# Sixteen attention batches written out where a loop held two of them

### What is the reference?

```python
# causal: 16 heads of 64; plain: 32 heads of 32; rope (cross): 16 heads of 8
qkv = einsum('bnd,ed->bne', xn, w_qkv)            # per batch, per head
sim = einsum('bhid,bhjd->bhij', q * scale, k)     # 128 x 128
attn = softmax(sim, axis=-1)
out = einsum('bhij,bhjd->bhid', attn, v)
x = layernorm(x + out_projection(out))            # each of the three attentions
```

### What was edited?

`bodies`, which all four compute engines of the three attentions use, no longer opens a loop. Every body, from -2 to the last, is emitted with a Python integer for its batch. All awaited values and addresses are then constants, `wait_alone` is one plain wait, and the loop's counter and branch are gone. The data instructions, their order on each engine and the buffers are those of before. The program holds twelve batches of instructions per stage and engine where it held two.

```diff
         def bodies(eng, body):
 
-            for b in range(-2, 2):
-                body(b, b % 2)
-            with eng.Fori(1, NB // 2 - 1) as i:
-                for u in range(2):
-                    body(i * 2 + u, u)
-            for b in range(NB - 2, NB + last_post):
+            for b in range(-2, NB + last_post):
                 body(b, b % 2)
```

### What did one profiled run look like?

How to read it: one execution, slowest core, us unless ns; L and a number is a source line. 1 busy time by engine, 2 the same in 40 slices (tenths; PEclk the granted TensorE clock), 3 DMA queues, 4 the chain that set the end, 5 groups by cost and what they waited for, 6 DMA issues and landing times. The chain is left out here.

```text
span 1358.7 us, 27040 instructions
## 1 busy us (share of the span) xinstructions
PE 977.5 (72%) x8048; PEld 738.5 (54%) x8079; DVE 833.3 (61%) x2193; ACT 710.1 (52%) x2761; POOL 379.6 (28%) x806
## 2 busy tenths in 40 slices
PE   3999999964000002799997799999999968877763
PEld 3777777752000001577775577777777734444453
DVE  4454555547997799634344466666666637787735
ACT  2776776753200000311111689998998827777733
POOL 1133322224400100500000024445445352554500
PEclk9999999996555556699999799999999977999987
DMA  6400000005022300200000000000000000000001
GB/s 154 109 1 0 0 0 0 1 1 68 8 39 41 62 0 0 63 1 1 0 0 0 1 2 1 0 0 0 0 0 0 2 1 1 0 0 0 1 1 31
DMA packets 29851, 20.09 MB, mean 15 GB/s; under 512 B 6961, under 2 KB 28353, under 8 KB 29553
## 3 DMA queue, kind: packets, MB, share of 16 engines
q1 hardware_dynamic: 27648, 17.22, 6.5%
q10 hardware_dynamic: 2144, 2.18, 0.6%
HBM read 15.18 MB, written 4.21 MB: 14 GB/s over the span
## 5 line engine op out<-in xcount | busy, mean ns | idle before, releaser
L413 ACT ACTIVATE plain_prob<-plain_psc,plain_negmax 128x128 f32<-128x128 f32 x512 | 184.1, 399 | 0.0
L963 PE MATMUL dtw_hi_bank<-const_f_sb,dtw_enter 16*128 16x16 f32 x2 | 0.6, 366 | 179.1 <-PEq L908 179.1
L413 ACT ACTIVATION_READ_ACCUMULATOR plain_prob<-plain_psc,plain_negmax 128x1 f32 x512 | 123.1, 240 | 0.0
L451 DVE TENSOR_REDUCE plain_negmax<-plain_psc 128x4 f32<-128x512 f32 x128 | 87.9, 687 | 39.4 <-PE plain_psc L270 39.2
L628 ACT ACT_TABLE_LOAD x3 | 3.8, 1283 | 196.7 <-PEq L960 180.8
L1225 ACT ACTIVATE moe_act<-moe_a 128x512 f32<-128x512 f32 x48 | 28.7, 598 | 142.5 <-PE moe_g L1166 142.5
L963 PEld LDWEIGHTS dtw_hi_bank<-const_f_sb,dtw_enter 16*128 16x128 f32 x2 | 0.5, 308 | 179.3 <-issue 179.3
L333 PE MATMUL plain_ppt<-const_f_sb,plain_prob 128*128 128x128 f32 x512 | 80.6, 281 | 23.4 <-DVE plain_prob L443 23.0
L413 ACT ACTIVATE rope_prob<-rope_psc,rope_negmax 128x128 f32<-128x128 f32 x256 | 90.8, 379 | 5.5 <-DVE rope_negmax L451 5.5
L413 ACT ACTIVATE causal_prob<-causal_psc,causal_negmax 128x128 f32<-128x128 f32 x256 | 90.8, 380 | 1.6 <-DVE causal_negmax L451 1.6
L443 DVE TENSOR_TENSOR plain_prob<-plain_prob,plain_share 128x512 f32<-128x512 f32 x128 | 88.9, 694 | 4.4
(11 more groups left out here) (388 smaller groups left out, 2725.5 us busy)
## 6 DMA issues: line engine op xcount, KB each, us to landing
raw_L_attn_w_qkv<-in_L_attn_w_qkv_dram SPq DMA_DIRECT2D x3, 512.0 KB, 11.2
w_L_ffn_c_fc<-in_L_ffn_c_fc_dram SPq DMA_DIRECT2D x1, 1536.0 KB, 7.0
w_L_attn_w_qkv<-in_L_attn_w_qkv_dram SPq DMA_DIRECT2D x1, 1536.0 KB, 6.3
dist_dram<-dtw_a SPq DMA_DIRECT2D x4, 256.0 KB, 2.3
out_dram<-x_all SPq DMA_DIRECT2D x1, 1024.0 KB, 5.1
cost_dram<-dtw_cost SPq DMA_DIRECT2D x3, 258.0 KB, 4.0
dtw_here<-cost_dram SPq DMA_DIRECT2D x3, 258.0 KB
dtw_above<-cost_dram SPq DMA_DIRECT2D x3, 258.0 KB
```

The costliest lines, as they stand in the source:

```text
L413: ins = act.activation(prob[ge % 2][:, n * P:(n + 1) * P], psc[ge % 4][:, n * P:(n + 1) * P], ACT.Exp, bias=negmax[:, ge % 4, n:n + 1], ac ...
L451: dve.tensor_reduce(negmax[:, gm % 4, :], psc[gm % 4][:, :].rearrange("p (h k) -> p h k", h=4), AX.X, ALU.max, negate=True).then_inc(max_r ...
L963: pe.matmul(hi_bank[:, 0:NB], enter[:, :], consts["ident"][0:NB, 0:NB], start=True, stop=True).then_inc(hi_made, 1)
```

### What were the times without the change?

| | before |
|---|---|
| time, median of three | 1359.6 us (1358.29 to 1362.02) |
| profiled execution: its time, its span | 1360.49 us, 1358.7 us |
| mean granted TensorE clock of the profiled run | 0.876 of full |
| TensorE matmul busy | 977.5 us (72%), 8048 instructions |
| VectorE, ScalarE, GpSimd busy | 833.3, 710.1, 379.6 us |
| instruction queues q8 and q14 | 27 packets, 0.44 MB; 32 packets, 0.25 MB |

### Faster or slower?

The kernel now needs 1.0% more time.

The changed kernel took 1375.6 us in the median (1365.03 to 1379.15, four runs) against 1360.07 us (1358.29 to 1362.02): a ratio of 1.0102, 95% interval 1.0054 to 1.0151. It is slower, where 1354.5 us was forecast. The profiled execution was its fastest, 1365.03 us, so the trace shows the loss at its smallest.

The account below looks back on a forecast made before the run. TensorE was taken to bound the causal stretch, and a TensorE, VectorE and ScalarE ring the rope. Gains of 2.4 (plain) + 1.2 (causal) + 1.8 (rope) = 5.4 us led to 1354.5 us expected, range 1346 to 1361 us.

Parts of the forecast that it names:

- The 0.38 us on GpSimd lie off the path.: GpSimd, every second copy of x: 0.38 us of branch idle time counts for nothing, since GpSimd waits for VectorE every batch.
- The rope wins 0.15 us a batch, by likeness.: Rope attention: removing register work saves 0.15 us per batch, taken by likeness to the plain batch; 1.8 us over twelve.
- A ring of engines that hand groups to one another: Rope attention: TensorE, VectorE and ScalarE pass groups along; most of their idle time is waiting for data, which stays.
- The causal wins 0.1 us, the plain 0.2 us.: Register work saved per batch: causal 0.1 us by likeness, plain 0.2 us; 1.2 and 2.4 us over twelve batches.
- The bound of 0.59 us for the causal batch: Causal loop: TensorE is busy 151.02 of 156.96 us, so at most 0.59 us per batch can be won.
- The plain figure: Plain batch: 0.08 us between a piece written out and in the loop, taken as three groups of eight, about 0.2 us.
- The sum of 5.4 us: All three attentions, twelve batches each: forecast gains of 2.4 + 1.2 + 1.8 us added together.
- The strongest way to the other side is the fetch of the longer program.: TensorE lacking instructions about 0.3 us in each of 36 batches: loss of some 5 us, 1365 us in all; held unlikely.

### Why was the prediction wrong?

**What happened.** Written out, the rope attention runs into a collision between GpSimd and VectorE, and TensorE's clock does the rest. GpSimd lost its register instructions: from the first operation of its layer norm to its product for kT (the keys of the next batch, laid out for the scores) it takes 4.29 us where it took 5.45 us, while VectorE's normalisation of the second group of heads comes 4.67 us after that operation where it came 4.64 us after it. So kT starts about 0.4 us ahead of the normalisation instead of 0.8 us behind its start. The normalisation, a step of the hand-over between TensorE, VectorE and ScalarE that sets the beat, then takes 1.21 us for 0.69 us, TensorE waits 1.50 us for 1.05 us, and the granted clock falls to half again and again. With the one wait added that makes kT after the normalisation, and all else as in the change, the kernel took 1357.4 us instead of 1375.6 us.

**How much is which.** The rope batch takes 10.16 us without the collision and 10.55 us with it at the full clock, which was seen with TensorE kept busy in its wait: 0.39 us, or 12 x 0.39 = 4.7 us. With the falls it took 11.88 us on average in the trace of the rope alone written out, that kernel's longest execution: 1.33 us more a batch, by estimate 16 us over twelve batches if all are alike. By the medians it is some 13 us: filling TensorE's wait took the falls away while the collision stayed, and the kernel took 1362.3 us for 1375.6 us. The falls are the larger part.

**"The 0.38 us on GpSimd lie off the path."** This step failed. The prediction saw GpSimd lose 0.38 us of idle time ahead of every second copy of x, and counted it as nothing because GpSimd waits for VectorE in every batch. GpSimd was off the path as something to be waited for, but its timing decided which of two engines held up the other. The profile before had two signs of it. GpSimd's copy of x took 0.60 us for 0.29 us in the batches where it began 0.24 us into VectorE's normalisation. And on entering the loop kT had started 0.23 us ahead of the normalisation, which took 1.36 us, and the clock fell to half. The Trainium skill, "SBUF — State Buffer", section "Who interferes with whom", says that a VectorE instruction with two SBUF inputs contends with a GpSimd one that reads SBUF, and that "issue order, not op shape, decides who blocks". This case agrees: with GpSimd second its copy was drawn out to 0.60 us, and with GpSimd first the normalisation went to 1.21 us.

**"The rope wins 0.15 us a batch, by likeness."** That term had the wrong sign: +0.30 us (10.56 for 10.26 us) in batches without a fall, and +1.6 us (11.88 us on average) with falls, in the trace of the rope alone written out. A ring of engines that hand groups to one another was treated as a stage from which time can only be taken away. Without the collision it did win 0.10 us.

**"The causal wins 0.1 us, the plain 0.2 us."** The direction holds, the sizes were off: 0.21 us and 0.03 us, 12 x 0.24 = 2.9 us together where 3.6 us were forecast. The bound of 0.59 us for the causal batch, from TensorE's busy time, held. The plain figure was read from one piece of 5.41 us written out against 5.49 us in the loop; fully written out that piece takes 5.52 us, so the 0.08 us were not the price of register work. The piece also spans two groups of heads and not three (the copies are at 795.88, 798.71 and 801.29 us), so by its own working it would have given 0.3 us a batch. The sum of 5.4 us, taken from 1359.6 us, gives 1354.2 us for the 1354.5 us forecast; neither slip bears on the miss.

**"The strongest way to the other side is the fetch of the longer program."** The side was the right one to fear and the cause was not. With all 1.48 MB of code fetched and the collision removed the kernel took 1357.4 us; with the rope alone written out, 0.85 MB and the collision, it took 1376.2 us.

**What stays open.** Whether writing out is a gain once the collision is gone: the ratio was 0.998 (0.995 to 1.0009), and 1.0012 (0.9973 to 1.0052) with the rope in its loop. The gain ahead of the rope, some 4 us in the traces, is of the size by which falls of the clock elsewhere move single runs. In the trace with kT made later, the end of the causal stage has a fall from 280 us that the trace of before does not have, and the last write of x there comes 8.88 us after the one before it, for 6.45 us; the changed kernel's trace has it too (8.87 us). The same trace reaches the rope 3.6 us ahead of before, but there its clock stays at half until about 1140 us, where before it rose near 1126 us, and the rope's first write of x comes 0.8 us later than before (1143.60 for 1142.83 us). Why one wait is followed by a fall of the clock and the next, as long, is not, is open as well.

### What carries over to other kernels?

Before overhead is taken from an engine off the path, look at what it will start earlier, and whether that shares anything with an engine on the path; an instruction whose duration varies from batch to batch (here 0.32 and 0.60 us for a copy on GpSimd) can mark such a place. If two such instructions must run near each other, order them with a wait, so that the one on the path goes first; here one wait on GpSimd won back 18 us. Where TensorE waits in every batch of a stage, read the granted clock there too: here 0.45 us more of waiting came with falls that cost 1.9 us in a batch (12.46 for 10.56 us).

### What did the runs show of the hardware that was not expected?

In the changed kernel the granted clock fell to half in rope batches where TensorE was never idle for more than 1.50 us at a stretch, and it stayed up in batches with 1.05 us (before) and 0.98 us (kT made later). It also fell after waits of 1.11 to 1.23 us, and three waits of 1.50 us passed without a fall, so the traces give no single length of wait that does it. The Trainium skill, "TensorE: Matmul & The Clock Gate", section "A second HAM failure mode: psum-queue depth-cycling", tells of short idle times between groups of matmuls, there from cycling through PSUM banks, that make the clock go back and forth between its two levels. The rope's traces agree, here with a wait for VectorE as the idle time: five falls between 1165 and 1282 us in the changed kernel and none in that stretch before.

A GpSimd product of 1.04 us drew out a VectorE instruction from 0.69 to 1.21 us where it started 0.38 us ahead, and to 0.82 us where it started 0.76 us ahead; GpSimd's own duration did not change. The other way round it did: in the kernel before, where VectorE's instruction started 0.22 us ahead (1157.35 against 1157.57 us), GpSimd's product took 1.42 us and VectorE's 0.75 us.
